# A decoder layer on one core: the slot of every step set anew, with the steps of sixteen expert jobs in the same tables

### What is the reference?

```python
def _layernorm(x): ...                       # over the last axis, 128 wide
# x: (16, 128, 128) f32, ctx: (16, 128, 64)
x = x + L0_attn(_layernorm(x))               # state-space scan, then top-1 of 4 experts, then a layernorm
...
    def step(h, inps):                       # one token of the scan, 16 states a channel
        bar_A = jnp.exp(jnp.minimum(d_t[:, :, None] * A, 2.0))
        bar_B = jnp.clip(d_t[:, :, None] * B_t[:, None, :], -2.0, 2.0)
        h = jnp.clip(bar_A * h + bar_B * x_t[:, :, None], -100.0, 100.0)
        y = jnp.sum(h * C_t[:, None, :], axis=-1) + x_t * D_param
...
x = x + L0_xattn(_layernorm(x), ctx, ctx)    # 128 queries on 128 keys for each of the 16 sequences
x = x + L0_ffn(_layernorm(x))                # top-2 of 8 experts, 512 hidden, 640 slots an expert
...
    pos = jnp.where(keep, idx * C + loc_sel, E * C)
    buf = jnp.zeros((E * C + 1, D), x.dtype).at[pos.reshape(-1)].set(xk)
    h = jax.nn.silu(jnp.einsum('ecd,ehd->ech', buf[:E * C].reshape(E, C, D), fc1_w) + fc1_b[:, None, :])
    y = jnp.einsum('ech,ehd->ecd', h, fc2_w) + fc2_b[:, None, :]
    combined = jnp.sum(gates[..., None] * ybuf[pos], axis=1)   # then + hidden, and a layernorm
```

### What was edited?

Every step's slot is written anew, for every engine by itself. Formulas that put one expert step in each slot (`expert_at`, `last_ups`, `last_down`, `last_sum`) become tables. The slots behind the scan go on to 205 in place of 99, and the loops over jobs behind the slots become tables too: one slot for every transpose, copy, up product, SiLU, down product, take-out and send, on each engine. Operations, tiles, buffers and semaphores are those of before. `firsts` is worked out in front of job 8's destinations, and the bias load is awaited in front of the first take-out.

```diff
-PLACES = {1: 73, 2: 85, 3: 90, 4: 98}
-FAR = [91, 91, 92, 92, 95, 95, 96, 97, 100, 100, 101, 101, 102, 102]
-JOB_SLOT = 97
-LAST_SLOT = 99
...
-    {"DVE": {0: 84, 2: 86, 3: 86, 4: 88, 5: 89, 9: 92, 13: 94, 14: 95, 17: 97, 19: 97, 22: 99},
-     "POOL": {0: 84, 3: 86, 13: 94},
-     "ACT": {5: 88, 6: 89, 10: 92, 11: 93, 15: 95, 18: 97},
-     "PE": {5: 88, 6: 89, 7: 91, 11: 93, 12: 94, 15: 95, 16: 96, 20: 98}},
...
+ {'DVE': {0: 127, 2: 130, 3: 132, 4: 139, 5: 139, 9: 151, 13: 151, 14: 151, 17: 151, 19: 151},
+  'POOL': {0: 119, 3: 131, 13: 150},
+  'ACT': {5: 139, 6: 140, 10: 142, 11: 151, 15: 156, 18: 164},
+  'PE': {5: 139, 6: 141, 7: 141, 11: 150, 12: 150, 15: 151, 16: 160, 20: 164}}]
+PLACES = {1: 99, 2: 127, 3: 139, 4: 155}
...
+LAST_SLOT = 205
...
+JTURN = [157, 164, 168, 168, 172, 173, 174, 187, 189, 192, 192, 194, 198, 201, 202, 204]
+JUP = [157, 157, 158, 158, 164, 164, 164, 164, 168, 168, 168, 168, 172, 172, 172, 172, 173, 173, 173, 173, 174, 174,
+ 174, 174, 183, 183, 187, 187, 189, 190, 190, 190, 190, 190, 190, 190, 192, 192, 192, 192, 193, 196, 196, 196,
+ 196, 196, 196, 201, 201, 201, 201, 201, 202, 202, 202, 202, 204, 204, 204, 204, 204, 205, 205, 205]
...
+JCOPY = [156, 164, 172, 172, 173, 173, 177, 183, 187, 189, 192, 193, 199, 200, 202, 204]
+JDOWN = [164, 164, 164, 164, 168, 170, 173, 173, 173, 173, 173, 173, 173, 174, 177, 183, 189, 189, 189, 189, 189, 192,
+ 192, 192, 192, 192, 192, 194, 199, 199, 201, 201, 202, 202, 204, 204, 205, 205, 205, 205]
...
+                for job in standing(JTURN, k):
+                    turn_job(job)
+                for m in standing(JUP, k):
+                    job_up(m)
+                for t in standing(JDOWN, k):
+                    job_down(t)
...
-            for job in range(1, JOBS):
-                turn_job(job)
-                if job == 1:
-                    job_up(1)
-                    job_down(0)
-                    continue
-                if job < JOBS - 1:
-                    job_up(job)
-                    job_down(job - 1)
-                    continue
```

More of the change, by code:

```diff
@@ L82, in tiles_before, with job_tile @@
     return sum(job_tiles(i) for i in range(n))
+def job_tile(t):
+    return (t // ET, t % ET) if t < E2 * ET else (E2 + (t - E2 * ET) // LT, (t - E2 * ET) % LT)
 def tiles_sent(n):
     return sum(job_tiles(i) for i in range(n % 2, n + 1, 2))
[L90 to L122, removed]
@@ L152 @@
-FAR_SLOT = 91
-FAR = [91, 91, 92, 92, 95, 95, 96, 97, 100, 100, 101, 101, 102, 102]
-LAST_FIRST = [3, 3]
-LAST_SECOND = [4, 4]
-JOB_SLOT = 97
-LAST_SLOT = 99
-FC = [7, 8, 9, 10, 11, 12, 13, 14]
-DECAYS = [-4, 0, 2, 6, 12, 15, 20, 24, 27, 31, 36, 40, 44, 49, 53, 56]
+PRE = [{'DVE': {5: -11, 11: -5, 12: -4, 14: -2, 0: -16},
+  'POOL': {5: -11, 7: -9, 8: -8, 11: -5, 15: 1},
+  'ACT': {1: -15, 2: -14, 3: -13, 4: -12, 6: -10, 7: -9, 11: -5},
+  'PE': {2: -14, 3: -13, 4: -12, 7: -9, 10: -6, 12: -4, 13: -3}},
+ {'DVE': {5: 6, 11: 10, 12: 12, 14: 14, 0: 0},
+  'POOL': {5: 5, 7: 7, 8: 7, 11: 8, 15: 14},
+  'ACT': {1: 2, 2: 2, 3: 2, 4: 4, 6: 8, 7: 7, 11: 10},
+  'PE': {2: 0, 3: 3, 4: 4, 7: 7, 10: 7, 12: 12, 13: 11}},
+ {'DVE': {5: 21, 11: 26, 12: 28, 14: 30, 0: 62},
+  'POOL': {5: 20, 7: 20, 8: 25, 11: 26, 15: 33},
+  'ACT': {1: 14, 2: 16, 3: 20, 4: 21, 6: 22, 7: 22, 11: 25},
+  'PE': {2: 15, 3: 19, 4: 20, 7: 21, 10: 26, 12: 47, 13: 30}},
+ {'DVE': {5: 37, 11: 43, 12: 44, 14: 46, 0: 40},
+  'POOL': {5: 35, 7: 41, 8: 41, 11: 41, 15: 42},
+  'ACT': {1: 33, 2: 35, 3: 35, 4: 36, 6: 42, 7: 37, 11: 43},
+  'PE': {2: 34, 3: 35, 4: 36, 7: 38, 10: 42, 12: 48, 13: 45}}]
@@ new lines @@
+MIX = [{'DVE': {1: 17, 4: 22}, 'ACT': {3: 20, 6: 22, 8: 26}, 'PE': {0: 16, 6: 23, 7: 24, 8: 24}},
+ {'DVE': {1: 34, 4: 39}, 'ACT': {3: 36, 6: 40, 8: 40}, 'PE': {0: 33, 6: 39, 7: 40, 8: 40}},
+ {'DVE': {1: 51, 4: 52}, 'ACT': {3: 52, 6: 54, 8: 55}, 'PE': {0: 50, 6: 53, 7: 55, 8: 55}},
+ {'DVE': {1: 75, 4: 75}, 'ACT': {3: 73, 6: 77, 8: 95}, 'PE': {0: 71, 6: 79, 7: 85, 8: 88}}]
+KV = [[27, 27, 29], [43, 44, 46], [49, 52, 51], [56, 72, 67]]
+ATT = [{'DVE': {0: 38, 2: 40, 3: 40, 4: 43, 9: 50, 13: 54, 14: 54, 17: 84, 19: 49, 22: 93},
+  'POOL': {0: 38, 3: 38, 5: 46, 13: 51, 14: 55},
+  'ACT': {1: 38, 4: 41, 5: 41, 6: 43, 10: 52, 11: 53, 14: 56, 15: 58, 18: 77},
+  'PE': {5: 41, 6: 43, 7: 48, 11: 53, 12: 53, 15: 58, 16: 81, 20: 72}},
+ {'DVE': {0: 54, 2: 56, 3: 56, 4: 59, 9: 61, 13: 79, 14: 76, 17: 94, 19: 95, 22: 100},
+  'POOL': {0: 53, 3: 55, 5: 60, 13: 72, 14: 79},
+  'ACT': {1: 56, 4: 56, 5: 56, 6: 60, 10: 64, 11: 71, 14: 81, 15: 86, 18: 99},
+  'PE': {5: 57, 6: 59, 7: 60, 11: 67, 12: 72, 15: 93, 16: 94, 20: 99}},
+ {'DVE': {0: 93, 2: 98, 3: 99, 4: 100, 5: 117, 9: 104, 13: 121, 14: 123, 17: 127, 19: 127, 22: 143},
+  'POOL': {0: 79, 3: 93, 13: 117},
+  'ACT': {5: 101, 6: 103, 10: 108, 11: 113, 15: 120, 18: 135},
+  'PE': {5: 101, 6: 104, 7: 112, 11: 113, 12: 116, 15: 127, 16: 128, 20: 128}},
+ {'DVE': {0: 106, 2: 112, 3: 114, 4: 117, 5: 118, 9: 124, 13: 131, 14: 133, 17: 139, 19: 139},
+  'POOL': {0: 105, 3: 106, 13: 130},
+  'ACT': {5: 118, 6: 120, 10: 121, 11: 122, 15: 135, 18: 137},
+  'PE': {5: 117, 6: 119, 7: 123, 11: 129, 12: 131, 15: 131, 16: 131, 20: 139}},
+ {'DVE': {0: 127, 2: 130, 3: 132, 4: 139, 5: 139, 9: 151, 13: 151, 14: 151, 17: 151, 19: 151},
+  'POOL': {0: 119, 3: 131, 13: 150},
+  'ACT': {5: 139, 6: 140, 10: 142, 11: 151, 15: 156, 18: 164},
+  'PE': {5: 139, 6: 141, 7: 141, 11: 150, 12: 150, 15: 151, 16: 160, 20: 164}}]
@@ new lines @@
+PLACES = {1: 99, 2: 127, 3: 139, 4: 155}
+FC = [7, 8, 9, 10, 11, 12, 13, 14]
+DECAYS = [-4, 0, 2, 6, 12, 15, 20, 25, 29, 31, 36, 41, 46, 50, 53, 54]
+LAST_SLOT = 205
+NEAR = [97, 99, 99, 101, 101, 101, 101, 101, 122, 139, 139, 139, 139, 139]
+FIRST = [106, 113, 113, 115, 118, 118, 119, 121, 121, 129, 131, 137, 141, 143]
+FAR = [150, 150, 150, 150, 150, 150, 150, 150, 150, 153, 164, 168, 168, 168]
+FAR_SLOT = 140
+LAST_FIRST = [173, 173]
+LAST_SECOND = [150, 172]
+GATE_SLOTS = [158, 168, 169]
+BIAS_SLOTS = [173, 173, 173]
@@ new lines @@
+UP = [[16, 17, 17, 21, 22, 22, 23, 23, 25, 26, 26, 27, 27, 29, 30, 31],
+ [32, 32, 33, 35, 37, 37, 38, 39, 40, 40, 42, 43, 44, 45, 46, 48],
+ [49, 50, 51, 51, 52, 52, 53, 54, 54, 55, 58, 58, 61, 61, 61, 62]]
+SILU = [[17, 17, 21, 21, 23, 23, 23, 23, 26, 26, 27, 27, 29, 29, 32, 32],
+ [33, 33, 34, 35, 36, 36, 39, 40, 41, 41, 43, 44, 44, 46, 46, 46],
+ [50, 50, 51, 51, 53, 53, 53, 54, 56, 57, 59, 59, 60, 62, 64, 65]]
+DOWN = [[23, 25, 25, 25, 26, 26, 27, 28, 30, 30, 30, 31, 34, 34, 36, 36],
+ [38, 40, 41, 42, 42, 44, 45, 45, 46, 47, 50, 50, 51, 52, 52, 52],
+ [54, 54, 54, 55, 55, 55, 55, 57, 59, 59, 62, 65, 72, 75, 81, 86]]
@@ new lines @@
+ADD = [[26, 30, 33, 38], [43, 46, 51, 54], [56, 59, 67, 87]]
+LUP = [67, 67, 67, 77, 79, 79, 80, 80, 87, 93, 93, 95, 98, 98, 99, 99, 99, 99, 99, 100, 107, 108, 108, 112, 112,
+ 112, 112, 114, 114, 116, 118, 118]
+LSILU = [67, 71, 73, 76, 76, 76, 77, 81, 83, 89, 95, 95, 95, 95, 95, 99, 99, 100, 101, 101, 101, 101, 105, 105, 105,
+ 111, 111, 113, 113, 116, 118, 119]
+LDOWN = [79, 85, 94, 98, 100, 100, 100, 101, 112, 112, 112, 113, 116, 118, 120, 124]
+LSUM = [95, 99, 105, 105, 109, 117, 122, 125]
@@ L160, with expert_at @@
+JSEND = [158, 158, 167, 172, 172, 175, 177, 177, 177, 177, 189, 189, 189, 189, 189, 189, 189, 190, 190, 193, 193, 193,
+ 193, 194, 194, 196, 198, 202, 204, 205, 205, 205, 205, 205, 205, 205, 205, 205, 205, 205]
+SPREAD = [177, 177, 177, 190, 196, 199, 205, 205]
 HERE = (2, 3, 4)
-UP0 = NS * PG + 1
 def pre_at(k, step, engine):
     return next((p for p in range(PG) if PRE[p][engine][step] == k), None)
-def expert_at(k, step):
-    g, r = divmod(k - NS - 1 - step, NS)
-    return g if r == 0 and 0 <= g < PG - 1 else None
+def expert_at(table, k, i):
+    return next((g for g in range(PG - 1) if table[g][i] == k), None)
@@ L175, in mix_at, with standing @@
+def standing(table, k):
+    return [i for i in range(len(table)) if table[i] == k]
 def mix_at(k, step, engine):
@@ L203, in places_at @@
     return next((g for g in PLACES if PLACES[g] == k), None)
[L206 to L219, removed]
 FIRST_SLOT = -NS
@@ L929, in late_spots, with last_gates @@
                 v.wait_ge(dve_done, n[0])
+            def last_gates():
+                keep_second(slice(0, TILES), TILES)
+                for r in range(2):
+                    link(v.tensor_tensor(g2[:, :, r], g2[:, :, r], keep[:, r, :], ALU.mult))
+                for r in range(2):
+                    do(v.tensor_tensor(loc[:, r, :, 0:MORE], oh[:, r, :, EM:E2],
+                                       g2[:, :, r:r + 1].to_broadcast([P, TILES, MORE]), ALU.mult))
+                v.wait_ge(dve_done, n[0])
+                link(v.tensor_tensor(g_more[:], loc[:, 0, :, 0:MORE], loc[:, 1, :, 0:MORE], ALU.add))
+                at["gates"] = n[0]
@@ new lines, in destinations @@
+            def destinations(job):
+                e, w = job % E2, job_tiles(job)
+                if job == E2:
```

(230 more changed lines are left out.)

32 lines of the change are left out of this document (7 added, 25 removed).

### What does the profiler show before the change?

How to read it: one execution, slowest core, us unless ns; L and a number is a source line. 1 busy time by engine, 2 the same in 40 slices (tenths; PEclk the granted TensorE clock), 3 DMA queues, 4 the chain that set the end, 5 groups by cost and what they waited for, 6 DMA issues and landing times.

```text
span 479.1 us, 6352 instructions
## 1 busy us (share of the span) xinstructions
PE 349.0 (73%) x1803; PEld 245.8 (51%) x1803; DVE 324.4 (68%) x1029; ACT 258.8 (54%) x471; POOL 226.0 (47%) x246
## 2 busy tenths in 40 slices
PE   2447469598986999979998987543268999898370
PEld 1213125364654646646567876432136667888360
DVE  4799998758998999997955385566634532212876
ACT  1947274867749795895556556221044444576012
POOL 4446844553454664363541107537544776444122
PEclk9999876898997999997999989965559999999695
DMA  6989920000000000000000001201102222115613
GB/s 122 289 210 337 331 81 0 0 1 0 2 0 0 2 1 1 1 1 0 1 2 2 1 1 43 69 22 34 50 14 71 61 74 65 57 51 170 229 58 88
DMA packets 35028, 30.46 MB, mean 64 GB/s; under 512 B 6176, under 2 KB 26867, under 8 KB 34992
## 3 DMA queue, kind: packets, MB, share of 16 engines
q1 hardware_dynamic: 32152, 25.79, 18.7%
q0 software_dynamic: 2752, 4.22, 2.7%
q10 hardware_dynamic: 88, 0.03, 0.0%
HBM read 16.88 MB, written 14.59 MB: 66 GB/s over the span
## 4 chain that ended last, share of the span: by engine, by line
PE 49%; DVE 24%; ACT 11%; issue 7%; DMA 3%; POOL 3%; DVEq 1%; SPq 0%; POOLq 0%; ACTq 0%
PE bank L1891 7%; PE bank L1695 7%; PE bank L1686 6%; PE bank L1903 6%; PE bank L1678 4%; ACT a L1457 3%; DVE bank L647 3%; DVE acc L748 2%; DVE h L660 2%; DVE stats L506 2%; PE bank L1795 2%; DVE hc L695 2%; PE bank L1656 2%; PE bank L1945 1%; POOL slots_in L1310 1%
## 5 line engine op out<-in xcount | busy, mean ns | idle before, releaser
L1353 POOL TENSOR_TENSOR yD<-yD,hc 128x512 f32<-128x512 f32 x64 | 83.4, 1304 | 86.4 <-DVE hc L695 82.9
L660 DVE TENSOR_TENSOR_SCAN h<-a,bank 128x512 f32<-128x512 f32 x64 | 77.7, 1214 | 1.5 <-ACT a L1457 1.1
L1686 PE MATMUL bank<-yD,w 128*128 128x512 f32 x96 | 55.7, 665 | 11.3 <-ACT hid L1478 11.3
L1678 PE MATMUL bank<-rows,selid 99*128 99x512 bf16 x128 | 49.5, 450 | 16.7 <-DVE h L660 8.3
L1310 POOL DMA_INDIRECT slots_in<-xrow,posu x46 | 45.5, 989 | 27.6 <-issue 9.3
L1695 PE MATMUL bank<-w,hid 128*128 128x128 f32 x384 | 56.1, 292 | 1.1 <-DVE acc L748 1.0
L1695 PEld LDWEIGHTS bank<-w,hid 128*128 128x128 f32 x384 | 51.3, 203 | 9.9 <-issue 6.3
L647 DVE TENSOR_TENSOR bank<-bank,u 128x512 f32<-128x512 f32 x64 | 43.5, 680 | 17.9 <-PE bank L1678 17.9
L1280 POOL TENSOR_TENSOR rstd<-vpe,nhalf 128x4 f32<-128x4 f32 (+2 forms) x22 | 22.2, 1009 | 67.0 <-DVE nmr L516 53.5
L1079 DVE TENSOR_TENSOR yslot<-bank,w 128x128 f32<-128x128 f32 x40 | 11.6, 292 | 56.2 <-PE bank L1903 52.6
L1410 POOL DMA_INDIRECT y_rows<-yslot,dest x34 | 33.2, 977 | 34.0 <-DVE yslot L1079 27.6
(11 more groups left out here) (239 smaller groups left out, 637.0 us busy)
## 6 DMA issues: line engine op xcount, KB each, us to landing
y_more<-yslot SPq DMA_DIRECT2D x12, 256.0 KB, 4.4
slots_in<-yslot SPq DMA_DIRECT2D x10, 258.0 KB, 6.3
y_rows<-yslot SPq DMA_DIRECT2D x8, 256.0 KB, 3.8
xe_tok<-slots_in SPq DMA_DIRECT2D x8, 193.5 KB, 2.5
xe_tok<-slots_in SPq DMA_DIRECT2D x8, 129.0 KB, 2.4
x_tok<-in_x_dram SPq DMA_DIRECT2D x4, 256.0 KB, 3.9
w<-in_L_attn_up_w_dram SPq DMA_DIRECT2D x1, 1024.0 KB
yD<-y_rows SPq DMA_DIRECT2D x4, 256.0 KB, 4.1
```

The lines of the kernel that those rows point to most:

```text
L660: ins = v.tensor_tensor_scan(state_of(k), decay_of(k).rearrange("p j n -> p (j n)"), drive_of(k), 0.0, ALU.mult, ALU.add)
L1353: pool.tensor_tensor(quad(yD, g), quad(yD, g), read_of(k), ALU.add).then_inc(summed, 1)
L1678: pe.matmul(bank[b][:], selid[:, row:row + 1].to_broadcast([3 * NROW, P]), rows[:, p % 2, :], start=True, stop=True).then_inc(done, 1)
L1686: pe.matmul(bank[UP_BANKS[f % 2]][:, 0:width(g)], w1[:, e, f * P:(f + 1) * P], grp(yD, g), start=True, stop=True).then_inc(up_ps, 1)
```

### How long did it take before?

| | |
|---|---|
| median of 3 runs | 477.77 us (476.89 to 478.48) |
| the profiled execution, its own time | 480.96 us |
| its span | 479.1 us |
| TensorE busy | 349.0 us (73%) |
| VectorE busy | 324.4 us (68%) |
| ScalarE busy | 258.8 us (54%) |
| GpSimd busy | 226.0 us (47%) |
| chain that ended last | PE 49%, DVE 24%, ACT 11%, issue 7% |

### What did the forecast say?

The prediction took TensorE to bound the sixteen jobs, the only gain it counted. Its sum was 477.8 - 6.6 = 471.2 us; it predicted 471.0 us, range 462.0 to 479.0.

### What happened to the run time?

The edit saved 3.5% of the run time.

| | before | after |
|---|---|---|
| median | 477.33 us (475.09 to 478.48, 4 runs) | 460.08 us (458.29 to 463.75, 4 runs) |
| ratio, 95% interval | | 0.9654 (0.9583 to 0.9725) |
| span of the profiled execution | 479.1 us | 457.6 us |
| TensorE busy | 349.0 us | 345.8 us |
| VectorE busy | 324.4 us | 323.5 us |

The kernel is 3.5% faster. The engines have as many operations as before, and TensorE is busy only 3.2 us less, so it was mostly idle time that went. The profiled executions of before (480.96 us by its own time) and of the fourth experiment (478.01 us) are among the slower ones of their kernels, so the two spans above lie 21.5 us apart where the medians lie 17.25 us apart.

What follows compares the result with a forecast made beforehand.

Steps and rivals of the forecast that it cites:

- the hole: Between 315 and 350 us, last two groups' attention, routing and dispatch: order almost kept, so TensorE's near idleness stays; no gain.
- two stages matter: The scan, VectorE and TensorE both about nine tenths busy, and 315 to 350 us, TensorE nearly idle; neither counted as gain.
- the scan counts for nothing: In the scan, steps shift by a slot or a few and no engine gets less work: nothing counted.
- The jobs' mechanism: In the sixteen jobs, copies run behind products: 12 or 13 of sixteen TensorE waits go, 12.5 x 0.53 = 6.6 us.
- an earlier start of job 0: Job 0 starts ahead of the last group's logits, 1.0 us sooner, taken back by the routing wait before job 1.
- The slower ending: Last group's logits behind job 0's products delay routing and job 2's load; scan waits worsen: 482 us; chance of slower 0.20.

Runs made afterwards that it cites:

- the fourth experiment: New order of the steps between scan and jobs on TensorE and ScalarE only, all else as in the kernel before: 473.46 us against 476.69 us, ratio 0.9934.

### Why was the prediction wrong?

- **The sum had no term for the main cause.** The forecast was 471.0 us, with 462.0 us as its lower end; 460.08 us was measured. The prediction went through the scan, the stretch from 315 to 350 us in which TensorE is nearly idle (the hole), and the sixteen expert jobs, and added up a gain in the jobs alone. The step that failed is its opening claim that two stages matter: the stretch between the scan's end and the last expert sum was never priced and so put at nothing without a reason. It holds the main cause. With the order of the steps between the scan and the jobs (the middle) alone new, the kernel took 463.34 us against 476.69 us, by the ratio of 0.9747 a gain of 12.1 us, and TensorE's idle time from the last quad's first up product to the last sum went from 13.6 to 4.2 us.
- **What stood there before.** Each engine does its steps in the order of its tables, and a step that waits held up those behind it. GpSimd's roots (the inverse roots of the layernorms) stood behind indirect DMA issues, about 1.27 us each, and behind a wait of 2.08 us for DMAs to land. VectorE waited 2.9 and 6.0 us for those roots. Its attention steps and expert sums behind the longer wait came late, and TensorE waited 3.0 and 2.3 us for them. With all of the middle new but GpSimd's order put back, VectorE waited 5.0 us in one piece for such a root again and the kernel took 470.37 us, a gain of 6.7 us in place of 12.1. With VectorE's order put back instead it took 468.89 us (7.7 us). With only TensorE's and ScalarE's orders new it took 473.46 us (3.1 us). So the cause lies in the orders of all the engines, and GpSimd's and VectorE's together give 9.0 of the 12.1 us on top of the other two. That the root behind the DMA issues is GpSimd's part of it is shown by its wait, gone with the new order and back with the old; which of VectorE's steps makes up its part stays open.
- **The hint was in the profile before.** The roots and the indirect DMAs were both among GpSimd's costliest groups, and VectorE's waits from 253 to 317.2 us name the roots: 7.1 and 2.9 us in two groups. A few slots of difference in a table are a small shift in number, but they carry a root across a DMA issue.
- **That the scan counts for nothing** held, within some 4 us. A kernel with only the scan's part of the tables new took 479.69 us against 476.69 us, but it routes one group on other values and is a weak witness. Kernels that kept the scan's old order reached its last state at 241.4 to 247.2 us, where the full change reached it at 241.8 us, and the gains of the middle and of the jobs make up the whole without it: 0.9747 times 0.9901 is 0.965, and 0.9654 was measured.
- **That the hole should stay** held: from the last sum to job 0's first product 36.6 us before and 35.9 us after.
- **The jobs' mechanism was right, its term too large.** The prediction had the copies run behind products, so that 12 or 13 of 16 waits for them would go, 6.6 us. Twelve went, and the waits fell by 6.1 us in the trace, from 8.5 to 2.4 us, but with only the jobs' tables new the kernel gained 4.7 us (3.1 to 6.4). Two things took some of it back. The last group's logits now stand behind job 0's products, as in the prediction's path to a slower kernel, and TensorE waits 1.9 us for that group's routing, where the sum had set 1.0 us against an earlier start of job 0. And behind that wait the clock was low, which was not in the sum. After the full change the granted clock, which had averaged 0.78 from 337 to 342 us, is at 0.56 from 342 to 347 us, where 0.50 is the lower level, 1.2 GHz, and 1.00 is 2.4 GHz; before, with no such wait there, it was 1.00 from 360 us on. Job 1's eight products then took 5.49 us, where before they took 2.85 us; in the kernel with only the jobs' tables new they took 4.41 us. The Trainium skill (TensorE: Matmul & The Clock Gate, Part 1: The HAM clock gate) says that the clock follows how busy the engine has lately been; this trace agrees, since the clock is low again after TensorE stood still for 1.90 us.
- **The slower ending**, 482 us from a late routing of the last group and a late load of a job, did not come. The routing was late, but the load was not: TensorE waited 0.6 us for one before and 0.5 us after.

### What carries over to other kernels?

When a change moves the order of the work, price every stretch in which the bottleneck engine is idle (here TensorE, 13.6 us in a stretch that the sum left out), and there follow each wait to the engine that stands behind the one named: TensorE's wait was for VectorE, VectorE's for a root of GpSimd, and the root stood behind GpSimd's DMA issues. On an engine that mixes short operations others wait for with DMA issues, try the short ones first, above all ahead of an issue that itself waits for a landing. Before a difference between two traces is put down to a change, look at the same stage in a kernel that has that stage unchanged.

### What did the runs show of the hardware?

- An indirect DMA of 128 rows keeps GpSimd for about 0.97 us and 0.30 us pass before the next, with the landing later: after the eighth of a batch had ended, the next, which waits for all eight to land, started 2.08 us later. The Trainium skill (Perfetto Trace Analysis, DMA Instruction — SWDGE (GPSIMD)) says that the profiled end of such an instruction is when its descriptors are made and not when the data has moved; these rows agree.
- One stage can take quite different times in kernels that have it unchanged: with one and the same order of the scan its last state started at 241.4 to 244.3 us in four kernels, and at 247.2 us in two more.
- The same products cost more behind a stretch in which TensorE is mostly idle: job 0's eight products, the first behind the hole (granted clock 0.50), took 4.67 us before, 4.78 us after and 5.46 us with only the jobs' tables new, where later jobs of the same shape took 2.75 us after (clock 1.00). A wait of 1.90 us for routing was followed by the lower level again: the eight products behind it took 5.49 us.
